# A transformer layer with a top-2 mixture of experts: the next expert's gate and up weights are loaded ahead of the down weights, and some routing steps stand elsewhere

### Which function is being tuned?

```python
def _L0_ffn_ref(x, router_logits, gating_einsum, linear, per_expert_scale, router_scale):
    ...
    logits = jnp.einsum('gsd,de->gse', router_input, router_logits.astype(dtype))
    probs = jax.nn.softmax(logits32, axis=-1)
    _, choices = jax.lax.approx_max_k(logits32, k=k)
    ...
    sorted_xs = x_flat[xs_indices, :]
    ...
    gate_out = jax.lax.ragged_dot(sorted_xs, w_gate.astype(dtype), group_sizes=tokens_per_expert)
    activation = jax.nn.gelu(gate_out[:, 0, :]) * gate_out[:, 1, :]
    expert_outputs = jax.lax.ragged_dot(activation, linear.astype(dtype), group_sizes=tokens_per_expert)
    expert_outputs = expert_outputs * per_expert_scale.astype(expert_outputs.dtype)[expert_indices, None]
    out = expert_outputs[xs_reverse_argsort].reshape((G, S, k, -1))
    out = jnp.einsum('blkd,blk->bld', out, combine_weights, preferred_element_type=out.dtype)
    return out
x = x + _L0_xattn_ref(_layernorm(x, axis=-1), ctx_512, ...)
x = x + _L0_attn_ref(_layernorm(x, axis=-1), ...)
x = x + _L0_ffn_ref(_layernorm(x, axis=-1), ...)
```

### What was edited?

SyncE's loop over the experts issues the gate and up weights of expert e+1 ahead of the down weights of expert e. GpSimd makes all eight one-hots of the second choice in group 3, where VectorE made four of them. GpSimd starts the gather of tile 3 ahead of its read of the table's last entry. ScalarE copies the tokens of group 2 ahead of the first exponent, and takes the second exponent after the logits of group 3 and the high part of tile 0's inputs. VectorE makes the low part of tile 0's inputs ahead of `below_top`, and the gelu of tile 0 ahead of the capture of tile 1 and the slot rows of group 2.

```diff
-    VECTOR_HOTS = [[(0, range(SOME))]] * 2 + [[(0, range(SOME)), (1, range(SOME // 2))]] * 2
-    POOL_HOTS = [[(1, range(SOME))]] * 2 + [[(1, range(SOME // 2, SOME))]] * 2
+    FIRST_CHOICE, SECOND_CHOICE = [(0, range(SOME))], [(1, range(SOME))]
+    VECTOR_HOTS = [FIRST_CHOICE, FIRST_CHOICE, FIRST_CHOICE + [(1, range(SOME // 2))], FIRST_CHOICE]
+    POOL_HOTS = [SECOND_CHOICE, SECOND_CHOICE, [(1, range(SOME // 2, SOME))], SECOND_CHOICE]
...
             with sp.Fori(2, E - 1) as e:
+                load_gate_up(e + 1)
                 load_down(e)
-                load_gate_up(e + 1)
             load_down(E - 1)
...
         pool.wait_ge(table_done, 1)
+        following(3)
         before_last = pool.value_load(table[0:1, LAST_AT:LAST_AT + 1], min_val=2 * E - 2, max_val=NSLOT - 4)
-        following(3)
         scatter(0)
...
         def rest():
+            tokens_out(2)
             exponent(EARLY, 1)
-            tokens_out(2)
             logits_out(2)
             tokens_out(3)
-            exponent(MID, 2)
+            logits_out(3)
             act.sem_inc(y_done, 1)
             inputs_high(0)
-            logits_out(3)
+            exponent(MID, 2)
             square_gate(0)
...
             hots(2, slice(0, 1))
+            inputs_low(0)
             below_top(MID, 2)
-            inputs_low(0)
             capture(0)
...
             inputs_low(1)
+            gelu(0)
             capture(1)
             rows_of_slots(2, slice(*HEAD))
-            gelu(0)
             activate(0, 0)
```

### What does the profiler show before the change?

One profiled execution on the slowest core, in us unless ns is written; L12 is line 12 of the kernel. 1 busy time (PEld: TensorE's weight loads), 2 busy tenths in 40 slices (PEclk: granted clock), 3 DMA queues, 4 the chain that ended last, 5 costly groups with the idle time before them and its releaser, 6 DMA issues.

```text
span 1094.8 us, 24779 instructions
## 1 busy us (share of the span) xinstructions
PE 1033.0 (94%) x9672; PEld 838.8 (77%) x9673; DVE 646.1 (59%) x1227; ACT 311.3 (28%) x523; POOL 151.4 (14%) x198
## 2 busy tenths in 40 slices
PE   5879999899999999999999999978899999999995
PEld 5768888788888888888888878746778787778784
DVE  4668887764554545454553657787664565564652
ACT  4233334221111212121121122221353454253432
POOL 0000010000000000000000002242333333333332
PEclk9989999999999999999999999989899999999999
DMA  7000030001100100001100422142553554653332
GB/s 263 13 3 10 5 101 2 3 1 59 39 1 3 55 18 26 1 2 59 39 1 1 144 81 83 72 137 88 135 173 59 163 126 96 171 166 64 89 61 44
DMA packets 45157, 72.74 MB, mean 66 GB/s; under 512 B 6433, under 2 KB 14753, under 8 KB 45089
## 3 DMA queue, kind: packets, MB, share of 16 engines
q1 hardware_dynamic: 28576, 43.53, 11.7%
q0 software_dynamic: 7920, 18.76, 9.2%
q10 hardware_dynamic: 8592, 9.44, 2.7%
HBM read 53.56 MB, written 18.16 MB: 66 GB/s over the span
## 4 chain that ended last, share of the span: by engine, by line
PE 76%; DVE 12%; issue 4%; DMA 4%; ACT 3%; POOL 0%; DVEq 0%; ACTq 0%; POOLq 0%; SPq 0%
PE proj L768 13%; PE proj L769 13%; PE proj L770 13%; PE core L1561 6%; PE core L1563 6%; PE core L1562 6%; DMA moe_xg<-xn_dram,moe_place_in 3%; PE proj L161 3%; PE proj L162 2%; PE proj L163 2%; PE core L237 2%; PE core L824 2%; PE core L254 1%; PE turn L811 1%; PE turn L1548 1%
## 5 line engine op out<-in xcount | busy, mean ns | idle before, releaser
L1561 PE MATMUL core<-moe_ew_hi,moe_xgt_hi 128*128 128x512 f32 x280 | 115.7, 413 | 3.2 <-DVE moe_half_gelu L1893 2.2
L1563 PE MATMUL core<-moe_ew_hi,moe_xgt_lo 128*128 128x512 f32 x280 | 111.4, 398 | 0.0
L1562 PE MATMUL core<-moe_ew_lo,moe_xgt_hi 128*128 128x512 f32 x280 | 111.3, 397 | 0.0
L768 PE MATMUL proj<-xt_hi,sa_wq_hi 128*128 128x512 f32 x256 | 102.2, 399 | 0.0
L769 PE MATMUL proj<-xt_lo,sa_wq_hi 128*128 128x512 f32 x256 | 100.0, 391 | 0.0
L770 PE MATMUL proj<-xt_hi,sa_wq_lo 128*128 128x512 f32 x256 | 99.8, 390 | 0.0
L768 PE MATMUL proj<-sa_wo_hi,sa_ot_hi 128*128 128x512 f32 x240 | 97.1, 405 | 0.0
L769 PE MATMUL proj<-sa_wo_lo,sa_ot_hi 128*128 128x512 f32 x240 | 93.6, 390 | 0.0
L770 PE MATMUL proj<-sa_wo_hi,sa_ot_lo 128*128 128x512 f32 x240 | 93.6, 390 | 0.0
L1006 DVE TENSOR_TENSOR sa_qt<-proj,consts 128x512 f32<-128x512 f32 x64 | 44.1, 689 | 77.0 <-PE proj L770 77.0
L1014 DVE TENSOR_TENSOR x<-proj,x 128x512 f32<-128x512 f32 x64 | 43.7, 682 | 68.7 <-PE proj L770 68.6
(11 more groups left out here) (266 smaller groups left out, 2183.9 us busy)
## 6 DMA issues: line engine op xcount, KB each, us to landing
moe_gu_raw<-experts_dram SPq DMA_DIRECT2D x34, 512.0 KB, 7.0
moe_dn_raw<-experts_dram SPq DMA_DIRECT2D x14, 512.0 KB, 5.7
out_dram<-x SPq DMA_DIRECT2D x4, 1024.0 KB, 4.5
x<-x_dram SPq DMA_DIRECT2D x1, 3072.0 KB, 14.3
raw<-aq_dram ACTq DMA_DIRECT2D x3, 1024.0 KB, 5.1
raw<-ao_dram ACTq DMA_DIRECT2D x3, 1024.0 KB, 5.4
xn_dram<-x SPq DMA_DIRECT2D x3, 1024.0 KB, 6.5
raw<-xq_dram ACTq DMA_DIRECT2D x4, 256.0 KB, 6.1
```

What stands on the lines that cost most here:

```text
L768: pe.matmul(out, lhs_hi, rhs_hi, start=first, stop=False)
L1561: pe.matmul(to, lhs_hi[:, c, :], piece_hi, start=(c == 0), stop=False)
L1562: pe.matmul(to, lhs_hi[:, c, :], piece_lo, start=False, stop=False)
L1563: mm = pe.matmul(to, lhs_lo[:, c, :], piece_hi, start=False, stop=(c == KC - 1))
```

### What were the times without the change?

| what | us |
|---|---|
| median of three runs | 1099.79 (1097.62 to 1100.02) |
| the profiled execution, its own time | 1096.54 |
| its span | 1094.8 |
| TensorE busy | 1033.0 (94%) |
| VectorE busy | 646.1 (59%) |
| ScalarE busy | 311.3 (28%) |
| GpSimd busy | 151.4 (14%) |

### What was expected?

TensorE was taken to bound the expert stage, with a VectorE and GpSimd chain setting the pace ahead of it; 6.8 us from the loop plus 2.0 us ahead of it made 8.8 us, giving 1091.0 us, range 1086.5 to 1097.0.

### Faster or slower?

Change in run time: -0.77%.

The changed kernel takes 1090.65 us (median of four runs, 1089.27 to 1092.3), the kernel before 1099.57 us beside it. The ratio is 0.9923, with a 95% interval of 0.9904 to 0.9942: 8.5 us faster, 6.4 to 10.6 (differences are the ratio times the kernel before, not the difference of the medians). The prediction was 1091.0 us.

A forecast was written before the change was run, and what follows sets the result against it.

The forecast's parts named there:

- The mechanism of the loop: Expert boundaries: gate and up loads leave some 8 us earlier, the gather ends near 816.5 to 817.5, before TensorE wants it.
- The way to a slower kernel that had been named: Expert boundaries: earlier loads hit the gather starting at about 802.6 and the scatter; 2.5 us more at five boundaries, about 1110 us.
- The loop's term: Five expert boundaries: nearly all of TensorE's 6.8 us of waiting for gathers is taken away.
- The term ahead of the loop: Routing to first table-dependent gather: table read off the path 0.9 us, plus 1.1 us kept from VectorE's earlier start; 2.0 us.
- the price of GpSimd's larger share of one-hots: Group 3, ahead of the inversion: four more one-hots at about 0.8 us, eight ending near 752.5, giving back part of VectorE's gain.
- the price of a table read: Ahead of the loop: the last table entry's read, 0.9 us, leaves the path of the gather TensorE awaits for 5.0 us.
- step that the first tile starts over a microsecond sooner: Ahead of the loop: VectorE starts the first tile over a microsecond sooner, as the middle exponent no longer holds ScalarE.

### Why was the prediction right, and where two of its terms were not?

The main cause is the order of the loads in SyncE's loop. With the gate and up weights of the next expert loaded ahead of the down weights of this one and nothing else changed, the kernel takes 0.9918 of the time before (0.9902 to 0.9933), 9.0 us less; with everything else of the change and the old order it takes 0.9995 (0.9985 to 1.0006). The whole change measured 0.9923, 1090.65 us, where 1091.0 us had been predicted.

**The mechanism of the loop was as forecast.** The prediction said that at five expert boundaries TensorE runs dry at the transpose of a gathered tile, since the gather starts just behind 2 MB of gate and up weights (3 MB with the down weights that go out ahead of those). The waits before show it (us in total, times, longest), from 800 us on:

```profile
PEld turn L1548 <- DMA moe_xg<-xn_dram,moe_place_in: 9.0, 5, 2.1
PE turn L1548 <- DMA moe_xg<-xn_dram,moe_place_in: 6.8, 5, 1.7
```

After the change neither line is there. The old kernel with only an eighth of the loop's weight bytes, issued in the old order at the old place, runs in 0.9922 of the time before (0.9904 to 0.9939). Its gather of 6.6 us is down to 3.4 us, with the scatter ahead of the gather and VectorE's work where they were. So the bytes make the gather long, not its place in its own queue. The Trainium skill, in "DMA: Bandwidth & Descriptors", section "Issuing engines are not separate DMA queues", says that transfers issued by SyncE, ScalarE or GpSimd run on the same 16 DMA engines and interleave. The 6.6 against 3.4 us agree with it: SyncE's loads delay GpSimd's gather.

**Nothing is taken off the loads; they are moved into slack.** The buffer pieces for gate and up come free as VectorE makes the low parts of the next expert, some 7 us before those for down (848.37 against 855.63). In the old order the wait for the down buffer stood ahead of them, and all six loads left within about 5 us, right ahead of the one gather that starts late, because VectorE's work of the boundary holds back the capture (its read of the tile's routing weights) that frees the gather's buffer. Now the gate and up loads leave one by one as their pieces come free. In the changed kernel the late gather behind them lands in 3.5 to 4.3 us over the five boundaries, where it took 6.2 to 7.0 us, and TensorE waits for none of them. The way to a slower kernel that had been named, the earlier loads hitting the earlier gather, did happen, but small and inside slack: that gather takes 3.4 to 4.2 us instead of 3.3 to 3.5 us. At the first boundary it starts at 804.32, lands 3.9 us later, and TensorE turns its tile (transposes it) at 810.36.

**The loop's term was too small: 6.8 us forecast, 8.0 us in the traces.** It had been read off as the idle time of TensorE's matmuls, five times 1.36 us. The loop, from ScalarE's first rounding of weights in it to its first rounding at the last boundary, shrank by 235.43 - 227.44 = 8.0 us. The rest is the restart. On the chain before, the four transposes behind such a wait take 0.66 us, and those without a wait, which overlap the end of the matmul ahead of them, add 0.44 us:

```profile
819.65 0.66 PE turn L1548 x4
...
829.07 0.44 PE turn L1548 x4
```

Five times 0.22 us is 1.1 us, and 6.8 + 1.1 = 7.9 us. It holds boundary by boundary too: where TensorE waited 1.25, 1.59, 1.43, 1.73 and 0.83 us, the stretch from one expert's first rounding to the next shrank by 1.49, 1.76, 1.66, 1.89 and 1.17 us. The idle time of the weight loads over the same five waits, 9.0 us, is above the measured 8.0 as the matmuls' 6.8 is below it; the forecast took the lower line and left out the restart.

**The term ahead of the loop was wrong: 2.0 us forecast, nothing clear of zero measured.** All edits but the order of the loads gave 0.9995 (0.9985 to 1.0006), which is 0.5 us and not clear of zero. Two steps failed: the price of GpSimd's larger share of one-hots above all, and the price of a table read.

- The forecast gave each of the four one-hots of group 3 that GpSimd takes over (matrices that the inversion multiplies to find the token of each slot) about 0.8 us, and its eight an end near 752.5 us that would give back only part of the gain. They took 7.7 us (747.49 to 755.23), and one of them took 2.41 us, from 750.41, beside VectorE's two subtractions from 750.07 to 752.43. The Trainium skill, in "SBUF — State Buffer", section "SBUF: two separate sides", says that a VectorE instruction with two inputs in SBUF and a GpSimd instruction that reads SBUF exclude each other, for the whole instruction of whichever starts first. The traces agree that the two hold each other up: VectorE's subtractions have two such inputs, and GpSimd's one-hots took 2.41 us beside them, and 1.89 and 1.20 us in the kernel with the new share alone, against 0.59 to 1.06 us without. They do not agree on who gives way. The one-hot of 2.41 us is stretched over both subtractions, and the one of 1.89 us starts at 749.78, 0.08 us ahead of the subtractions, and is still the one that is stretched; the two subtractions take 2.54 instead of 2.36 us. Before, GpSimd was done at 749.91, ahead of VectorE's subtractions at 750.98. With the new share alone the kernel is 1.5 us slower (ratio 1.0014, 1.0005 to 1.0024). The changed kernel with the old share took 0.9901 (0.9884 to 0.9917) of the time before, against 0.9923 (0.9904 to 0.9942) with the new one; these intervals overlap.
- The read of the table's last entry was priced at 0.9 us. From the end of VectorE's last table write to the start of the gather of tile 3 it is 764.89 - 762.12 = 2.77 us before and 766.80 - 764.51 = 2.29 us after: 0.5 us. All moves ahead of the loop (of the table read, the exponents, the gelu and the first tile's low part) without the new share of one-hots give 1.1 us (ratio 0.9990, 0.9978 to 1.0002), not clear of zero.

**The two nearly cancel, and the traces show it more sharply than the times.** Take the stretch from the turn of tile 0 to the start of the gather of tile 3. It lasts 34.9 to 35.9 us in the three kernels with neither the moves nor the new share, 32.8 us in the two with the moves and the old share, 36.6 us in the one with the new share alone, and 35.2 and 35.3 us in the two with both. So in this stretch the moves give 2.1 to 3.1 us, and the share takes 2.4 to 2.5 us back. The forecast's step that the first tile starts over a microsecond sooner held: its first gate matmul comes 2.1 to 2.2 us after the turn of tile 0 in the four kernels with the moves, 3.7 to 3.9 us in the four without. What the forecast did not have is the clock. In the first tile TensorE's granted clock was below full speed without the moves (0.61 to 0.80 in the four kernels) and 1.00 with them. In the kernel before TensorE had stood idle for 2.7 us just ahead of it, in the changed one for 1.0 us. Between 733 and 740 us, first the kernel before, then the changed one (stretch, length, busy time of TensorE, its weight loads, VectorE, ScalarE and GpSimd with counts, granted clock, DMA share, GB/s):

```profile
733.00:740.00 7.00, 7.00 (x22) 5.63 (x23) 5.08 (x32) 0.72 (x2) 1.19 (x1) 0.61 0.18 40
...
733.00:740.00 7.00, 5.69 (x26) 4.49 (x27) 6.34 (x38) 1.05 (x3) 1.19 (x1) 1.00 0.17 40
```

The idle stretch that the new share makes has a second cost. With both the moves and the share, TensorE idles 4.8 us ahead of the inversion, with the share alone 1.4 us, with the moves and the old share 0.3 us or not at all. In the changed kernel, idle for 4.83 us, it comes back at half its clock: between 755 and 760 us the changed kernel's granted clock is 0.50, 1.2 of 2.4 GHz. The same view of the changed kernel there:

```profile
750.00:755.00 5.00, 0.49 (x3) 0.07 (x1) 4.06 (x6) 0.63 (x1) 5.00 (x5) 0.86 0.49 140
755.00:760.00 5.00, 4.68 (x17) 4.30 (x18) 2.52 (x7) 0.60 (x1) 0.22 (x1) 0.50 0.29 87
```

The eight matmuls of the inversion take 1.94 us there and 1.01 us before, where the granted clock is 1.00 from 750 to 760 us. That lies on the path to the tables, since VectorE waits for the inversion (3.2 us), and the gather of tile 3 waits for the tables.

So the total came out within 0.4 us of the forecast by luck, because the two terms were off in opposite directions: the loop gave 1.2 us more than was forecast, and the part ahead of it 0.5 us where 2.0 us had been forecast.

### What carries over to other kernels?

When one sequencer fills several buffers, try its loads in the order in which their buffers come free, not in the order in which the data is used: here a wait for the late buffer at the head held back the early ones, and then all of them left at once. Look at which small, urgent transfer starts just behind such a burst; its time to landing beside its time in a quiet stretch (6.6 against 3.5 us here) shows what the burst costs. Whether it matters is read from the wait behind it: only the part past the engine's need counts (1.4 us on average here). Before work is handed to GpSimd, look at what VectorE does in the same stretch and at who waits for the last piece: four one-hots of 0.3 us taken from VectorE cost 1.5 us here (0.5 to 2.6).

### What did the runs show of the hardware?

- In the loop of the kernel before, a gather of one tile took 3.3 to 3.7 us in a quiet stretch and 6.2 to 7.0 us just behind 3 MB issued within 5 us. In the changed kernel, among or just behind loads spread over some 9 us, it took 3.4 to 4.3 us.
- GpSimd's 128x128 one-hot, else 0.59 to 0.62 us in the changed kernel, took 2.41 us when it started 0.34 us after VectorE's two subtractions with two SBUF inputs each, and ended 0.39 us after them. One that started 0.08 us ahead of such subtractions took 1.89 us.
- After 4.83 us of idle time TensorE's eight inversion matmuls ran in 1.94 us instead of 1.01 us, at a granted clock of 0.50.
- On the chain of waits, four transposes behind a wait for a gather take 0.66 us, and without a wait they add 0.44 us.
